# A recommendation tower on one core: which of the selected tables cover which batch tiles, and what ScalarE takes over

## The chip, the core and the metric

The kernel runs on one core of a Trainium2 chip. Five engines with queues of their own work side by side: TensorE (PE: matmuls, and its weight loads as PEld), VectorE (DVE), ScalarE (ACT), GpSimd (POOL) and SyncE (SP), the last two here for transfers. The metric is device time in microseconds (us) for one execution, lower is better.

## The reference, cut to what matters

For each of 512 samples one row is taken from each of 26 tables (128 wide); with the sample's own bottom vector that makes 27 features. Their pairwise products and the bottom vector go through three layers.

```python
e = jnp.stack([tbl_0[ids[:, 0]], tbl_1[ids[:, 1]], ..., tbl_25[ids[:, 25]]], axis=1)   # 512 x 26 x 128
all_emb = jnp.concatenate([bottom[:, None, :], e], axis=1)                             # 27 features
gram = jnp.einsum('bfd,bgd->bfg', all_emb, all_emb)
z = gram[:, TRIU_I, TRIU_J]                                                            # 351 pairs
h = jnp.concatenate([z, bottom], axis=1)
h = jnp.maximum(h @ W_top1 + b_top1, 0.0)     # 479 -> 512
h = jnp.maximum(h @ W_top2 + b_top2, 0.0)     # 512 -> 256
y = h @ W_top3                                # 256 -> 1
```

Fourteen of the tables have 1000 rows, the others 1250 to 125000.

## The kernel before

The batch is cut into four tiles of 128 samples, t = 0 to 3. `embT` holds the 27 features of all samples, transposed: 128 partitions by 512 samples by 32 slots, so that two neighbouring elements of one slot lie 32 elements apart. Slots 27 to 31 are padding.

**Two ways to get rows.** Rows of most tables are gathered: GpSimd issues one indirect DMA for each table and tile (L398), tile by tile, and TensorE transposes them four slots at a time (a "quad", `turn_quad`, L439; q20 is tile 2's quad 0). A gather for tile 2 or 3 waits until the quad of the tile two before has been turned. Eleven of the tables with 1000 rows (`ONEHOT`) can be *selected* instead: SyncE loads the whole table, ScalarE rounds it to a high part (`high_parts`, L814), VectorE makes the rest (`low_parts`, L692) and one-hot columns from the ids (`one_hot`, L687), and TensorE multiplies high and low part with them (`select`, L446 and L448: 16 matmuls for each table). The ids come to all partitions by a matmul with a selector (`sel`, L561) and two ScalarE copies (`less`, L803 and L804). The result of a table is moved into its slot of `embT` by ScalarE (`move_turned`, L640).

Of the eleven, the first nine are selected for all 512 samples in the main stage (o0 to o8). The tenth (o9) is selected in the stage for the first two tiles (`columns`, 256 samples). Step `l0` (`late`), behind tile 0's products, selects the tenth and the eleventh for tiles 2 and 3 (`LATE_TILES = 2`), and ScalarE moves both slots at once (`move_late`, L650). For tiles 0 and 1 the eleventh table is gathered, so they have 16 gathers each and tiles 2 and 3 have 15: 62.

**The rest.** `gram(t)` (L496) makes the pairwise products of a tile by 128 matmuls, with a pair of samples in each. VectorE and ScalarE move them into `pairs` in 20 and more small copies (L660, "pieces"; steps m). `CUTS` says how many pieces of tile 0 each engine moves in m00, before the late step's copy, and how many in m01, behind it: 20 for VectorE, 14 and 6 for ScalarE. `pairs` must be cleared before (`clear`, L706) and the padding slots set to zero (`pad`, L709; tile 0's by ScalarE at L796). Then come layer 1 (L505 and L509, relu on ScalarE at L823), layer 2 (L537) and layer 3 (L544) of a tile.

**What sets the order.** Each engine walks through one written list, in which o, q, g, m, l, a, b and c stand for select, quad, gram, move, late and the three layers:

```python
ORDER = """
    o0 o1 o2 q00 o3 q01 o4 r0 o5 q02 o6 q03 o7 q10 o8 q11 o9
    q12 q13 g0 m00 l0 m01 g1 m10 q20 q21 m11 q22 a00 a01 a02 q23 a03 g2 m2 b0 q30 a10 a11 a12 a13 c0 q31 b1 q32
    a20 a21 q33 c1 g3 m3 a22 a23 zt b2 f3 zh z1 z2 c2
"""
```

In `gram(t)` tile 0 waits for the moves up to o9, tile 1 for those up to q13. Tile 1 begins without the late copy and waits for it (`s_rest`) only ahead of the products that go to the bank in which the late results lie; tiles 2 and 3 wait for it at their start. `QUADS_BY_DVE` names the quads that VectorE moves; the others are ScalarE's. Before the stage VectorE makes the selectors of tables 3 to 10 (L715) and clears half of `pairs`.

Of the kernel before, what the change touches and what calls it, by code (L numbers as in the profile page):

```python
# [37 lines left out]
ONEHOT = 11  # L38
LATE_TILES = 2
HALVED = (0, 1)  # L40
# [5 lines left out]
EARLY = 2  # L46
FILLS = 3
ONEHOT_TABLES = [f for f in range(NTAB) if VOCAB[f] == TROWS][:ONEHOT]
GATHER_TABLES = [f for f in range(NTAB) if f not in ONEHOT_TABLES]
# [105 lines left out]
BEFORE = [max((m for m in range(n) if BANK[m] == BANK[n]), default=None) for n in range(len(TURNS))]  # L155
QUADS_BY_DVE = ("q12", "q20", "q22", "q30", "q31", "q32", "q33")
BY_DVE = [step == "quad" and f"q{t}{i}" in QUADS_BY_DVE for step, t, i in TURNS]
# [16 lines left out]
HEAD = 8  # L174
CUTS = {0: (20, 14), 1: (10, 10)}

# [20 lines left out]
def columns(k):  # L197

    return (0, LATE_TILES * P) if k == FULL - 1 else (0, B)

# [10 lines left out]
def build(nc, bottom, ids, ids_onehot, tables, w1_pairs, w1_bottom, b1, w2, b2, w3, out):  # L211
    ctx = ExitStack()
    with ctx:
# [45 lines left out]
        idb_ps = [all_ps[0:TP, IDB_BANK + n, :, :].rearrange("p n b -> p (n b)") for n in range(2)]  # L259
        late_ps = all_ps[:, LATE_BANK, :, :].rearrange("p (k t) b -> p k (t b)", k=2)  # L260

# [28 lines left out]
        s_lastquad = sem("s_lastquad")  # L290
        s_pad0 = sem("s_pad0")
        s_rest = sem("s_rest")
# [121 lines left out]
        def _(pe):  # L414
# [50 lines left out]
            def late():  # L465

                pe.wait_ge(s_less, ONEHOT)
                for k in range(FULL - 1, ONEHOT):
                    for c in range(CHUNKS // 2):
                        if k == FULL:  # L470
                            pe.wait_ge(s_lo, low_steps(k, c))
                            pe.wait_ge(s_pick, k * CHUNKS // 2 + c + 1)
                        first = LATE_TILES * P if k == FULL - 1 else 0
                        last = select(late_ps[:, k - FULL + 1, :], k, c, first, first + B - LATE_TILES * P)
                last.then_inc(s_late, 1)

            def gram(t):
                wait_turns(pe, last_turn(t) if t else turn("onehot", 0, FULL - 1))
                if t:
                    pe.wait_ge(s_pad, t)  # L480
                else:
                    pe.wait_ge(s_pad0, 1)
                if t == LAST:
                    pe.wait_ge(s_lastquad, 1)
                if t >= LATE_TILES:
                    pe.wait_ge(s_rest, 1)
                    pe.wait_ge(s_pairD, moved(DVE, t))
                    pe.wait_ge(s_pairA, moved(SCALAR, t))
                for m in range(PRODUCTS):
                    if t == 1 and m == LATE_BANK * IN_BANK:  # L490
                        pe.wait_ge(s_rest, 1)
                    b0 = t * P + m * PACK
                    at = m % IN_BANK * PAIR * NF
                    for left in (0, PAIR):
                        two = embT[:, b0 + left:b0 + left + PAIR, :]
                        last = nc.tensor.matmul(  # L496
                            product_banks(t)[left * SLOT:left * SLOT + PAIR_ROWS, m // IN_BANK, at:at + PAIR * NF],
                            two.rearrange("p b s -> p (b s)")[:, 0:PAIR_ROWS], two[:, :, 0:NF], start=True, stop=True)
                    if t == LAST and m == PRODUCTS // 2 - 1:
                        last.then_inc(s_half, 1)  # L500
                last.then_inc(s_gram, 1)
# [54 lines left out]
            def spread_ids(k):  # L556
                if k >= 2:
                    pe.wait_ge(s_less, k - 1)
                if k > AHEAD:
                    pe.wait_ge(s_sel, 2)  # L560
                nc.tensor.matmul(idb_ps[k % 2], sel[:, k, :], idval[:], start=True, stop=True).then_inc(s_idmm, 1)  # L561
# [62 lines left out]
        def move_turned(copy, n, step, t, i, done):  # L624
# [15 lines left out]
            copy(dst, src).then_inc(done, 1)  # L640

        def move_last_slots(copy):

            slots = quad_slots(*LAST_QUAD)
            copy(embT[:, LAST * P:B, slots[SPLIT_QUAD]:slots[-1] + 1],
                 all_ps[:, SECOND_BANK, SPLIT_QUAD:len(slots), :].rearrange("p s b -> p b s")).then_inc(s_lastquad, 1)

        def move_late(copy):
            width = ONEHOT - FULL + 1
            copy(embT[:, LATE_TILES * P:B, FULL:ONEHOT + 1],  # L650
                 late_ps[:, 0:width, :].rearrange("p k b -> p b k")).then_inc(s_rest, 1)

# [24 lines left out]
        def _(dve):  # L677
# [17 lines left out]
            def late_one_hot(begin, end):  # L695

                k = FULL
                dve.wait_ge(s_less, k + 1)
                dve.wait_ge(s_turn, turn("onehot", 0, FULL - 1) + 1)
                for c in range(begin, end):  # L700
                    nc.vector.tensor_scalar(pick[:, c, :, 0:LATE_TILES * P], idb[:, k % IDBS, :, LATE_TILES * P:B], rowid[:, c:c + 1],
                                            None, ALU.is_equal).then_inc(s_pick, 1)
# [10 lines left out]
            dve.wait_ge(s_ident, 1)  # L713
            def selectors(first, end):
                nc.vector.tensor_copy(sel[:, first:end, :],  # L715
                                      ident[:, first:end].unsqueeze(2).to_broadcast([P, end - first, TP])).then_inc(s_sel, 1)

            selectors(0, AHEAD + 1)
            dve.wait_ge(s_idrow, 16)
            dve.wait_ge(s_idzero, 1)  # L720
            nc.vector.tensor_copy(idval[0:ONEHOT].rearrange("o (t p) -> o t p", t=TILES),
                                  idrow[:].rearrange("o (p t) -> o t p", t=TILES)).then_inc(s_idval, 1)
            selectors(AHEAD + 1, ONEHOT)
            clear(0, PAIR_CHUNKS // 2)
            dve.wait_ge(s_rowid, 1)
# [5 lines left out]
            for step, t, i in STEPS:  # L731
# [22 lines left out]
                if step == "gram" and t == 0:  # L754
                    pad(1)
                    clear(PAIR_CHUNKS // 2, PAIR_CHUNKS)
                    dve.wait_ge(s_clear, PAIR_CHUNKS)
                if step == "gram" and t == 1:
# [32 lines left out]
        def _(act):  # L791
# [3 lines left out]
            nc.scalar.copy(scratch[:], zeros[:, 0:1])  # L795
            nc.scalar.copy(embT[:, 0:P, NF:SLOT], zeros[:, 0:P].unsqueeze(2).to_broadcast([P, P, SLOT - NF])).then_inc(s_pad0, 1)  # L796

# [29 lines left out]
            high_parts(0)  # L827
            less(1)
            high_parts(0, 1)
            less(2)  # L830
            high_parts(1)
            high_parts(1, 1)

            for step, t, i in STEPS:
# [4 lines left out]
                if step in ("bottom", "onehot", "quad"):  # L839
# [4 lines left out]
                    if step == "quad" and (t, i) == LAST_QUAD:  # L844
                        act.wait_ge(s_turn, n + 1)
                        move_last_slots(nc.scalar.copy)
                if step == "late":
                    act.wait_ge(s_late, 1)
                    move_late(nc.scalar.copy)
                if step == "move":  # L850
                    if t == 0:
                        act.wait_ge(s_clear, PAIR_CHUNKS)
                    if t == LAST:
# [76 lines left out]
```

## Time and profile before

| | |
|---|---|
| time, median of 3 runs (lowest to highest) | 107.86 us (107.77 to 107.87) |
| the profiled execution: time, span | 107.88 us, 106.1 us |
| TensorE busy, matmuls | 97.7 us (92%), 1034 matmuls |
| VectorE busy | 78.2 us (74%) |
| ScalarE busy | 71.3 us (67%) |
| GpSimd busy | 63.8 us (60%) |
| shares of the chain that ended last | POOL 31%, PE 25%, issue 12%, DVE 12%, ACT 11%, DMA 6% |

The span runs from the first instruction to the last; some 1.8 us of the execution lie around it. Of an engine the busy time counts what its instructions take, overlaps once. A matmul's duration includes the pipeline's depth, so the pace of matmuls is read from start to start. "Idle before" is the time in which an engine had nothing to do ahead of an instruction, and the releaser is what ended it. The chain is followed back from the last instruction; "issue" in it is time in which an engine waited for nothing that the profile shows.

### The profile page before, as it was taken

The page shows a single profiled execution, that of the slowest core. Times are in us where ns is not written, and L with a number is a line of the kernel's source. Part 1 is how long each engine was busy: PE and PEld are TensorE (multiplying, and loading weights), DVE is VectorE, ACT ScalarE, POOL GpSimd, SP SyncE. Part 2 cuts the span into 40 slices and gives each one's busy share as a digit, 9 for nine tenths or more (in the row PEclk, how much of TensorE's full clock was granted, in tenths as well). Part 3 has the DMA queues.
Part 4 walks back from the last instruction along what each step waited for, and adds up shares of the span by engine and source line. Part 5 has one row for each costly group of instructions (what it writes and reads, how often), then busy time and mean ns, then how long its engine had stood idle before and what let it go on. Part 6 is the DMA issues. An engine that isn't in the chain of part 4 may idle for free.

```text
span 106.1 us, 2672 instructions
## 1 busy us (share of the span) xinstructions
PE 97.7 (92%) x1034; PEld 83.9 (79%) x1034; DVE 78.2 (74%) x177; ACT 71.3 (67%) x173; POOL 63.8 (60%) x69
## 2 busy tenths in 40 slices
PE   5969999999999999991999989999999979989992
PEld 1338788888888888891999979889997959988991
DVE  5799999999969989989649889904984223885211
ACT  4866599899899896871248769954994232898121
POOL 3777777777787787777777777777777700000000
PEclk9999999999999999999999999999999999999999
DMA  1589999999784973556221227222222100000000
GB/s 29 178 212 241 233 260 230 243 250 215 221 199 113 256 229 53 143 114 185 56 56 49 56 58 240 57 66 56 56 49 53 49 25 6 0 9 0 0 0 1
DMA packets 6087, 12.05 MB, mean 114 GB/s; under 512 B 2040, under 2 KB 3052, under 8 KB 6074
## 3 DMA queue, kind: packets, MB, share of 16 engines
q1 hardware_dynamic: 4068, 7.79, 27.5%
q0 software_dynamic: 1984, 4.07, 16.7%
q8 instruction: 8, 0.13, 0.5%
q14 instruction: 5, 0.04, 0.1%
q10 hardware_dynamic: 22, 0.02, 0.1%
HBM read 11.87 MB, written 0.00 MB: 112 GB/s over the span
## 4 chain that ended last, share of the span: by engine, by line
POOL 31%; PE 25%; issue 12%; DVE 12%; ACT 11%; DMA 6%; DVEq 0%
POOL emb L398 31%; DVE pairs L660 10%; PE all_ps L496 9%; ACT pairs L660 9%; PE all_ps L509 6%; DMA emb<-in_tbl,idx 4%; PE all_ps L537 4%; PE all_ps L439 2%; DMA idx<-in_ids 2%; ACT h L823 2%; PE all_ps L612 2%; PE all_ps L505 1%; DVE embT L709 1%; DVE embT L640 1%; PE all_ps L551 1%
## 5 line engine op out<-in xcount | busy, mean ns | idle before, releaser
L398 POOL DMA_INDIRECT emb<-in_tbl,idx x62 | 63.0, 1016 | 20.1 <-issue 18.6
L446 PE MATMUL all_ps<-pick,hi 125*128 125x512 f32 (+1 forms) x96 | 34.6, 370 | 1.0 <-DVE lo L692 1.0
L448 PE MATMUL all_ps<-pick,lo 125*128 125x512 f32 (+1 forms) x96 | 33.9, 364 | 0.0
L660 DVE COPY pairs<-all_ps 27x128 f32<-27x128 f32 (+10 forms) x86 | 23.0, 267 | 10.4 <-PE all_ps L496 7.8
L687 DVE TENSOR_SCALAR pick<-idb,rowid 125x1024 fp32r<-125x1024 f32 x40 | 29.2, 762 | 1.8 <-PE all_ps L448 1.2
L660 ACT COPY pairs<-all_ps 27x128 f32<-27x128 f32 (+9 forms) x90 | 22.2, 247 | 11.4 <-PE all_ps L496 9.2
L446 PEld LDWEIGHTS all_ps<-pick,hi 125*128 125x128 f32 x96 | 18.1, 188 | 4.5 <-issue 1.5
L640 ACT COPY embT<-all_ps 128x512 f32<-128x512 f32 (+1 forms) x20 | 17.5, 945 | 5.9 <-PE all_ps L448 3.1
L448 PEld LDWEIGHTS all_ps<-pick,lo 125*128 125x128 f32 x96 | 18.1, 189 | 2.7
L509 PE MATMUL all_ps<-pairs,w1p 128*128 128x128 f32 x128 | 16.4, 275 | 0.0
L509 PEld LDWEIGHTS all_ps<-pairs,w1p 128*128 128x128 f32 x128 | 15.3, 192 | 0.0
L496 PEld LDWEIGHTS all_ps<-embT 128*59 128x59 f32 x512 | 14.2, 134 | 1.1 <-DVE embT L640 0.8
L692 DVE TENSOR_TENSOR lo<-raw,hi 125x512 fp32r<-125x512 f32 x22 | 14.9, 678 | 0.2 <-ACT hi L814 0.2
L496 PE MATMUL all_ps<-embT 128*59 128x54 f32 x512 | 14.7, 218 | 0.4 <-DVE embT L640 0.2
L814 ACT CAST hi<-raw 125x1024 fp32r<-125x1024 f32 (+1 forms) x13 | 11.9, 925 | 3.8 <-DMA raw<-in_tbl 3.1
L439 PE MATMUL all_ps<-ident,emb 128*128 128x128 f32 x62 | 9.5, 276 | 3.3 <-DMA emb<-in_tbl,idx 2.1
L439 PEld LDWEIGHTS all_ps<-ident,emb 128*128 128x128 f32 x62 | 7.1, 141 | 5.1 <-issue 4.2
L640 DVE COPY embT<-all_ps 128x512 f32<-128x512 f32 (+2 forms) x7 | 4.5, 648 | 4.8 <-PE all_ps L439 4.7
L803 ACT COPY idb<-all_ps 125x512 f32<-125x512 f32 x11 | 6.7, 610 | 0.4 <-PE all_ps L561 0.4
L804 ACT ACTIVATE idb<-all_ps 125x512 f32<-125x512 f32 x11 | 6.8, 616 | 0.0
L537 PE MATMUL all_ps<-h,w2s 128*128 128x128 f32 x48 | 6.2, 281 | 0.4 <-ACT h L823 0.3
L537 PEld LDWEIGHTS all_ps<-h,w2s 128*128 128x128 f32 x48 | 5.6, 191 | 0.9 <-ACT h L823 0.9
(43 smaller groups left out, 53.6 us busy)
## 6 DMA issues: line engine op xcount, KB each, us to landing
raw<-in_tbl SPq DMA_DIRECT2D x10, 448.0 KB
w1p<-in_w_pairs SPq DMA_DIRECT2D x4, 256.0 KB, 3.8
emb<-in_tbl,idx POOLq DMA_INDIRECT x62, 4.1
raw<-in_tbl SPq DMA_DIRECT2D x10, 52.0 KB
w2s<-in_w SPq DMA_DIRECT2D x1, 512.0 KB
raw<-in_tbl SPq DMA_DIRECT2D x2, 224.0 KB
bot<-in_bottom SPq DMA_DIRECT2D x1, 256.0 KB, 9.2
w1b<-in_w_bottom SPq DMA_DIRECT2D x1, 256.0 KB, 3.7
```

The source lines that it names most:

```text
L398: pool.indirect_dma_start(emb[:, t % 2, slot - FIRST_GATHERED, :], None, tables[f], bass.IndirectOffsetOnAxis(ap=idx[:, t, f:f + 1], axis= ...
L439: last = nc.tensor.transpose(all_ps[:, bank, k, :], emb[:, t % 2, slot - FIRST_GATHERED, :], ident[:])
L446: nc.tensor.matmul(acc, hi[:, k % SPLITS, chunk, :], pick[:, c, half, first:end], start=(c + half == 0), stop=False)
L448: last = nc.tensor.matmul(acc, lo[:, k % SPLITS, chunk, :], pick[:, c, half, first:end], start=False, stop=(chunk == CHUNKS - 1))
L496: last = nc.tensor.matmul(product_banks(t)[left * SLOT:left * SLOT + PAIR_ROWS, m // IN_BANK, at:at + PAIR * NF], two.rearrange("p b s -> ...
L509: last = nc.tensor.matmul(acc, w1p[:, c, n * P:(n + 1) * P], pairs[:, c, t * P:(t + 1) * P], start=False, stop=(c == PAIR_CHUNKS - 1))
L537: last = nc.tensor.matmul(h2_ps[:, n, :], w2s[:, k, n * P:(n + 1) * P], h1[:, t % 2, k, :], start=(k == 0), stop=(k == N1 - 1))
L640: copy(dst, src).then_inc(done, 1)
L660: copy(dst.rearrange("p g (k m) -> p g k m", k=BANKS)[:, :, banks], src.rearrange("p k m g -> p g k m")[:, :, banks]).then_inc(done, 1)
L687: nc.vector.tensor_scalar(pick[:, c], idb[:, k % IDBS], rowid[:, c:c + 1], None, ALU.is_equal).then_inc(s_pick, 1)
L692: nc.vector.tensor_tensor(half_chunks(lo[:, k % SPLITS], step), half_chunks(raw[:, k % RAWS], step), half_chunks(hi[:, k % SPLITS], step), ...
L814: nc.scalar.copy(split_chunks(hi[:, k % SPLITS], k, step), split_chunks(raw[:, k % RAWS], k, step)).then_inc(s_hi, 1)
```

## The change

`LATE_TILES` goes from 2 to 1. With it the eleventh table is selected for tiles 1 to 3 (384 samples) in the late step, and gathered for tile 0 alone: 16 gathers for tile 0 and 15 for each other, 61. The tenth table is selected for all samples in the stage, so the late step has one table left: 16 matmuls of 384 columns in place of 32 of 256, and one slot to move. `gram(1)` waits for that copy before its first product.

ScalarE takes from VectorE: the selectors of tables 3 to 10 (behind the second `less`), three of the four clears, tile 1's pad (behind q13's move) and the move of quad q12. In m00 it moves 9 pieces of tile 0 instead of 14, in m01 11 instead of 6.

```diff
-LATE_TILES = 2
+LATE_TILES = 1
+CLEARS = 3
-QUADS_BY_DVE = ("q12", "q20", "q22", "q30", "q31", "q32", "q33")
+QUADS_BY_DVE = ("q20", "q22", "q30", "q31", "q32", "q33")
-CUTS = {0: (20, 14), 1: (10, 10)}
+CUTS = {0: (20, 9), 1: (10, 10)}
 def columns(k):
-    return (0, LATE_TILES * P) if k == FULL - 1 else (0, B)
+    return 0, B
@@ TensorE, late()
+                k = FULL
                 pe.wait_ge(s_less, ONEHOT)
-                for k in range(FULL - 1, ONEHOT):
-                    for c in range(CHUNKS // 2):
-                        if k == FULL:
-                            pe.wait_ge(s_lo, low_steps(k, c))
-                            pe.wait_ge(s_pick, k * CHUNKS // 2 + c + 1)
-                        first = LATE_TILES * P if k == FULL - 1 else 0
-                        last = select(late_ps[:, k - FULL + 1, :], k, c, first, first + B - LATE_TILES * P)
+                for c in range(CHUNKS // 2):
+                    pe.wait_ge(s_lo, low_steps(k, c))
+                    pe.wait_ge(s_pick, k * CHUNKS // 2 + c + 1)
+                    last = select(late_ps, k, c, 0, B - LATE_TILES * P)
                 last.then_inc(s_late, 1)
@@ TensorE, gram(t)
                 if t >= LATE_TILES:
                     pe.wait_ge(s_rest, 1)
+                if t > 1:
                     pe.wait_ge(s_pairD, moved(DVE, t))
                     pe.wait_ge(s_pairA, moved(SCALAR, t))
                 for m in range(PRODUCTS):
-                    if t == 1 and m == LATE_BANK * IN_BANK:
-                        pe.wait_ge(s_rest, 1)
@@ move_late
-            width = ONEHOT - FULL + 1
-            copy(embT[:, LATE_TILES * P:B, FULL:ONEHOT + 1],
-                 late_ps[:, 0:width, :].rearrange("p k b -> p b k")).then_inc(s_rest, 1)
+            copy(embT[:, LATE_TILES * P:B, ONEHOT], late_ps).then_inc(s_rest, 1)
@@ VectorE
-            selectors(AHEAD + 1, ONEHOT)
-            clear(0, PAIR_CHUNKS // 2)
             dve.wait_ge(s_rowid, 1)
...
                 if step == "gram" and t == 0:
-                    pad(1)
-                    clear(PAIR_CHUNKS // 2, PAIR_CHUNKS)
-                    dve.wait_ge(s_clear, PAIR_CHUNKS)
+                    clear(CLEARS, PAIR_CHUNKS)
+                    dve.wait_ge(s_clear, PAIR_CHUNKS - CLEARS)
+                    dve.wait_ge(s_clearA, CLEARS)
@@ ScalarE
+            def pad(t):
+                nc.scalar.copy(embT[:, t * P:(t + 1) * P, NF:SLOT],
+                               zeros[:, 0:P].unsqueeze(2).to_broadcast([P, P, SLOT - NF])).then_inc(s_padA, 1)
+            def clear(first, end):
+                for c in range(first, end):
+                    nc.scalar.copy(pairs[:, c, :], zeros[:]).then_inc(s_clearA, 1)
...
             less(0)
             high_parts(0)
             less(1)
+            act.wait_ge(s_ident, 1)
+            selectors(nc.scalar.copy, AHEAD + 1, ONEHOT, s_selA)
             high_parts(0, 1)
             less(2)
+            clear(0, 1)
             high_parts(1)
             high_parts(1, 1)
+            clear(1, CLEARS)
...
+                if step == "gram" and t == 0:
+                    pad(1)
```

## Rows read from the trace of the kernel before

**Rows 1.** The page's 40 slices of the span: granted TensorE clock in tenths.

```profile
PEclk9999999999999999999999999999999999999999
```

**Rows 2.** Waits of all engines: engine, line, releaser; us in total, times, longest.

```profile
ACT hi L814 <- DMA raw<-in_tbl: 3.1, 3, 1.3
...
PE all_ps L439 <- DVE pairs L660: 0.7, 2, 0.5
```

**Rows 3.** The chain that ended last, in order of time: start us, us, what.

```profile
44.29 1.02 POOL emb L398
...
45.62 4.20 DMA emb<-in_tbl,idx
...
85.72 0.43 issue
86.15 0.64 PE all_ps L439 x4
...
87.43 0.10 issue
```

**Rows 4.** Gathers (line 398) between 83 and 84.5 us.

```profile
L398 POOL DMA_INDIRECT emb<-in_tbl,idx x2: 943/945/947, 82.3 to 83.5; - x2
...
DMA to landing us min/median/max: 2.5/2.5/2.6
```

**Rows 5.** Timeline of PE: start us, us, engine, line, operation, count, [idle before, releaser].

```profile
11.53 0.48 PE L446 MATMUL all_ps<-pick,hi 125*128 125x512 f32 x1
...
41.13 0.48 PE L446 MATMUL all_ps<-pick,hi 125*128 125x512 f32 x1
...
44.63 0.39 PE L448 MATMUL all_ps<-pick,lo 125*128 125x512 f32 x1
...
45.22 0.36 PE L446 MATMUL all_ps<-pick,hi 125*128 125x256 f32 x1
...
47.09 0.28 PE L448 MATMUL all_ps<-pick,lo 125*128 125x256 f32 x1
...
49.95 0.63 PE L439 MATMUL all_ps<-ident,emb 128*128 128x128 f32 x4 [2.13 <-DMA emb<-in_tbl,idx]
50.51 3.68 PE L496 MATMUL all_ps<-embT 128*59 128x54 f32 x128
54.11 0.39 PE L446 MATMUL all_ps<-pick,hi 125*128 125x256 f32 x1
...
58.14 3.68 PE L496 MATMUL all_ps<-embT 128*59 128x54 f32 x128
```

**Rows 6.** Timeline of ACT from the middle of the stage to gram 2.

```profile
27.76 1.14 ACT L640 COPY embT<-all_ps 128x512 f32<-128x512 f32 x1 [0.51 <-PE all_ps L448]
...
47.41 0.60 ACT L640 COPY embT<-all_ps 128x256 f32<-128x256 f32 x1 [0.64 <-PE all_ps L448]
...
54.28 3.89 ACT L660 COPY pairs<-all_ps 27x128 f32<-27x128 f32 x14 [2.94 <-PE all_ps L496]
58.25 0.61 ACT L650 COPY embT<-all_ps 128x512 f32<-128x512 f32 x1
...
68.50 0.71 ACT L640 COPY embT<-all_ps 128x512 f32<-128x512 f32 x1
```

**Rows 7.** Timeline of ACT in the first 18 us.

```profile
2.77 0.84 ACT L796 CAST embT<-zeros 128x640 f32<-128x640 bf16 x1
...
7.52 0.62 ACT L814 CAST hi<-raw 125x512 fp32r<-125x512 f32 x1 [0.94 <-DMA raw<-in_tbl]
...
12.48 1.05 ACT L814 CAST hi<-raw 125x1024 fp32r<-125x1024 f32 x1 [1.29 <-DMA raw<-in_tbl]
```

**Rows 8.** Timeline of DVE: start of the stage, and around gram 0.

```profile
8.17 0.69 DVE L692 TENSOR_TENSOR lo<-raw,hi 125x512 fp32r<-125x512 f32 x1 [0.24 <-ACT hi L814]
...
49.40 0.47 DVE L701 TENSOR_SCALAR pick<-idb,rowid 125x512 fp32r<-125x512 f32 x1
...
54.30 6.19 DVE L660 COPY pairs<-all_ps 27x128 f32<-27x128 f32 x20 [2.06 <-PE all_ps L496]
```

More of the change, by code:

```diff
@@ L259, in build @@
         idb_ps = [all_ps[0:TP, IDB_BANK + n, :, :].rearrange("p n b -> p (n b)") for n in range(2)]
-        late_ps = all_ps[:, LATE_BANK, :, :].rearrange("p (k t) b -> p k (t b)", k=2)
+        late_ps = all_ps[:, LATE_BANK, 0:TILES - LATE_TILES, :].rearrange("p t b -> p (t b)")
         def product_banks(t):
@@ L290, in build @@
         s_lastquad = sem("s_lastquad")
-        s_pad0 = sem("s_pad0")
+        s_padA = sem("s_padA")
+        s_selA = sem("s_selA")
+        s_clearA = sem("s_clearA")
         s_rest = sem("s_rest")
@@ L478, in gram @@
                 wait_turns(pe, last_turn(t) if t else turn("onehot", 0, FULL - 1))
-                if t:
-                    pe.wait_ge(s_pad, t)
+                if t < 2:
+                    pe.wait_ge(s_padA, t + 1)
                 else:
-                    pe.wait_ge(s_pad0, 1)
+                    pe.wait_ge(s_pad, t - 1)
                 if t == LAST:
@@ L559, in spread_ids @@
                 if k > AHEAD:
-                    pe.wait_ge(s_sel, 2)
+                    pe.wait_ge(s_selA, 1)
                 nc.tensor.matmul(idb_ps[k % 2], sel[:, k, :], idval[:], start=True, stop=True).then_inc(s_idmm, 1)
@@ L640, in move_turned, with selectors @@
             copy(dst, src).then_inc(done, 1)
+        def selectors(copy, first, end, done):
+            copy(sel[:, first:end, :],
+                 ident[:, first:end].unsqueeze(2).to_broadcast([P, end - first, TP])).then_inc(done, 1)
         def move_last_slots(copy):
@@ L700, in late_one_hot @@
                 for c in range(begin, end):
-                    nc.vector.tensor_scalar(pick[:, c, :, 0:LATE_TILES * P], idb[:, k % IDBS, :, LATE_TILES * P:B], rowid[:, c:c + 1],
+                    nc.vector.tensor_scalar(pick[:, c, :, 0:B - LATE_TILES * P], idb[:, k % IDBS, :, LATE_TILES * P:B], rowid[:, c:c + 1],
                                             None, ALU.is_equal).then_inc(s_pick, 1)
@@ L713, in _ @@
             dve.wait_ge(s_ident, 1)
[L714 to L718, printed above, removed]
+            selectors(nc.vector.tensor_copy, 0, AHEAD + 1, s_sel)
             dve.wait_ge(s_idrow, 16)
@@ L795, in _ @@
             nc.scalar.copy(scratch[:], zeros[:, 0:1])
-            nc.scalar.copy(embT[:, 0:P, NF:SLOT], zeros[:, 0:P].unsqueeze(2).to_broadcast([P, P, SLOT - NF])).then_inc(s_pad0, 1)
+            def pad(t):
[4 more added lines that the diff above has]
+                    nc.scalar.copy(pairs[:, c, :], zeros[:]).then_inc(s_clearA, 1)
+            pad(0)
             def less(k):
@@ L851, in _ @@
                     if t == 0:
-                        act.wait_ge(s_clear, PAIR_CHUNKS)
+                        act.wait_ge(s_clear, PAIR_CHUNKS - CLEARS)
+                        act.wait_ge(s_clearA, CLEARS)
                     if t == LAST:
```

## The prediction

> **What bounds the kernel now.** I read the granted clock first, then the waits, then the chain that ended last, then the timelines of each engine around the places that the chain names. The clock is the upper of its two levels (2.4 GHz, granted 1.0) in every slice [rows 1], the slice with TensorE's longest wait included, so every duration below is taken at that level. TensorE is busy for 92% of the span, so what can be gained lies in its few gaps. Two of these touch the change.
>
> The first is in the middle. TensorE stands idle for 2.13 us, released by a gather [rows 5]: quad q13 (tile 1) can't be transposed until its last table row lands, 4.20 us after the gather's issue at 45.62 [rows 3]. The chain runs through gathers up to that point. q13 stands ahead of tile 0's products in TensorE's order, so the whole second half starts when it is through, at 50.51 [rows 5].
>
> The second is late. q33 (tile 3's last quad) starts at 86.15 after 0.43 us that the chain calls issue [rows 3]. I read it as the last gather: that one starts at 83.5 and lands 2.5 to 2.6 us later [rows 4], so at 86.0 to 86.1, within 0.15 of the start. The bank that q33 needs and the eviction of q32 had long been free. Two shorter waits of the same kind (0.7 us together, ahead of q22 and q23) show as waits for VectorE [rows 2], though nothing those transposes need comes from it then. They don't reach the end: gram 2 waits for q23's eviction, which ScalarE takes up at 68.50 directly behind its last piece of tile 1 [rows 6], while TensorE had q23 ready before that.
>
> **One gather fewer.** Tile 1 now has 15 gathers, so q13's last one is the one before, issued 1.33 us earlier (44.29 instead of 45.62). With the same landing time [rows 3] it lands near 48.5 instead of 49.81. Tile 3's last gather moves from 83.5 to about 82.2 (82.3 is its forerunner's start) and lands at 84.8 [rows 4].
>
> **The tenth table at full width.** All 16 products of o9 take 512 columns instead of 256. Sixteen of 512 take 3.50 us from the first start to the last (41.13 to 44.63); sixteen of 256 take 1.87 (45.22 to 47.09) [rows 5]. So the last of o9 starts at 45.22 + 3.50 = 48.72 and ends 0.39 later at 49.11. That is 1.63 us more on TensorE. It fills most of the 2.13 us gap: q12 and q13 follow at 48.95 and 49.40 without waiting for the gather, and are through at 49.85.
>
> The next wait is then another. Gram 0 needs o9's eviction in embT. It starts at 49.15 and is now 512 wide. This eviction writes one slot in 32, and costs 1.14 us at 512 and 0.60 at 256 [rows 6]. It ends at 50.29. From an eviction's end to the first product of a gram took 0.10 to 0.11 us at gram 3 [rows 3], so gram 0 starts at 50.40, against 50.51: **0.11 us** gained of the 2.13, and TensorE idles some 0.5 us for an eviction instead. VectorE's pickers for table ten were already made at full width; nothing is added there.
>
> **The late part.** Before: 32 products of 256 columns, 4.03 us from the first (54.11) to gram 1's start (58.14) [rows 5], with an eviction of 512 elements into two neighbouring slots, 0.61 us from 58.25 [rows 6]. It ran beside gram 1, which needs that bank only for its last quarter. Now: 16 products of 384. No row has that width; half way between the two prices it is (3.50 + 1.87) / 2 = 2.69 us, bounds 2.4 and 3.0. Gram 0 ends at 50.40 + 3.60 = 54.00, the last late product starts at 56.69 and ends 0.33 later at 57.02, and ScalarE starts the eviction at 57.06. Its m00 list is cut to 9 pieces, at 3.89 / 14 = 0.28 each from 54.17 [rows 6]: free at 56.7, just before the result.
>
> This eviction is now on the path, as gram 1 waits for it before its first product. 384 elements into one slot: half way between 0.60 and 1.14, 0.87 us. If a single slot cost no more than two neighbouring ones (0.61 for 512 elements [rows 6]) it would be about 0.5, and at the price of 512 elements 1.14; these are the bounds. I take 0.87, since both one-slot rows lie on that line. Gram 1 starts at 57.06 + 0.87 + 0.11 = 58.04, against 58.14: **0.10 us** ahead in all. So the late part, with fewer columns, takes 4.04 us to gram 1's start as before: what its products save goes to an uncovered eviction.
>
> The rows show one-slot writes dearer than two-slot writes. The Trainium skill, SBUF — State Buffer, section "Door 1: The DMA port swizzle", says that consecutive accesses within one 16-byte line run at full bandwidth and that each crossing to a new line pays a penalty. By that rule every element of a one-slot write (128 bytes apart) pays, as in the sum; without it gram 1 would start at about 57.7. It speaks against this change, which turns the two-slot eviction into a wider one-slot one.
>
> **What moves to ScalarE.** At the start ScalarE idles 0.94 us before the second half of the first table (start 7.52), and 2.2 us in its two later waits for table data, the last 1.29 long (0.94 of the 3.1 taken off) [rows 2, 7]. The selectors (1000 elements, SBUF to SBUF) come into the first gap. A ScalarE cast of 1024 elements takes 1.05 us [rows 7] and the next can start 0.1 before its end, so they run from 6.46 and the next can start at 7.43 to 7.5: hidden by some hundredths. If their broadcast source costs what it costs in the pad copy (0.84 for 640 elements [rows 7], so up to 1.3 for 1000) the overhang is 0.2 us. It would pass on in full: the low part behind it starts at 8.17 after a wait for it, VectorE then has no gap up to the second table's first low part [rows 8], on which TensorE's start of that table at 11.53 hangs; from there it has no gap before q13 [rows 5]. I take 0, bounds 0 to 0.2. The first clear (about 0.6 us) lies in a gap of 0.9, the next two (1.2 with overlap taken off: 1.1) in the gap of 1.29. VectorE wins nothing by the 1.7 us that leave it, since it waited for ScalarE's first ids anyway.
>
> Before gram 0's results (54.17), ScalarE now has o9's eviction, q12's (0.71), q13's and pad 1 (0.84): free near 52.5, so hidden. VectorE was idle 2.06 us there [rows 8]. It starts the four late pickers 1.74 us later (49.15 for 47.41), and each, half as wide again as the 0.47 us of before [rows 8], costs at most 0.24 more: 2.7 in all. Against that stands q12's eviction that leaves it (0.71): 2.06 - 2.7 + 0.71 leaves about 0.1 us idle, and the pad and the clear that leave it as well come on top, so this is hidden too. After the late eviction ScalarE has 11 pieces left, to 57.93 + 3.1 = 61.0 [rows 6]; q20's transposes need them at gram 1's end, 58.04 + 3.60 = 61.64. Hidden, by 0.6 us. If that cover went, each further 0.28 us piece would count in full.
>
> **The sum.** 0.10 us at gram 1 carries unchanged through ScalarE's 21 pieces and two evictions to gram 2, and through the same engine's lists to the second layer of tile 1. Before q33 TensorE finishes the first-layer product at 85.72, now at 85.62; the gather has landed at 84.8. The 0.43 us goes: 0.10 + 0.43 = **0.53 us**. Everything from q33 to the last output is one chain (transposes, eviction, gram 3, pieces, layers) that the change doesn't touch. The profiled execution took 107.88 us with a span of 106.10; the new span is 105.57, 107.35 in all. The median of the runs shown is 107.86, 0.02 below the profiled one, so I predict 107.35.
>
> **The rivals.**
> (1) The second gap is not the gather but TensorE's own latency. Then only 0.10 us is won: 107.76. For it: the chain names no gather there. Against it: the landing fits to 0.15 us, and other quads follow a first-layer product without a gap. Chance 0.08.
> (2) The cover is thinner: selectors 0.1 to 0.2 over, late eviction at 1.14, or the 384 products at the upper bound, two of these together costing about 0.3: 107.65. Chance 0.14.
> (3) One-slot evictions cheaper at 384: 0.5 instead of 0.87, 106.98. Against it stand both one-slot rows. Chance 0.08.
> (4) Slower. The selectors on ScalarE read a broadcast source and write rounded values, and no row has this form. At twice the price, 2.0 us from 6.46, the second half of the first table starts at 8.4 instead of 7.52, and the 0.9 us passes through the gapless stage: 107.35 + 0.9 = 108.25. It ends above the time before once the selectors take over 1.7 us, and by more than 0.2% from 1.9 us on. Chance 0.09.
> (5) The diff does a thing other than it says: none that I can find; the 61 gathers follow from the slots.
>
> **How the numbers follow.** Forecast 0.61, with a range of its own of 107.15 to 107.55. What a measurement of this kernel can tell from no change is 0.2%, 0.22 us: faster is below 107.64, slower above 108.08. Faster: 0.61 + 0.08 + about half of (2), 0.76 less 0.02 for what I haven't seen, so 0.74. Slower: 0.09. Same: 0.17. The range reaches up past (1) and (2) and down to (3): 106.95 to 107.80.
>
> **What would show it.** Right: no wait before q13; some 0.5 us before gram 0, released by ScalarE's copy to embT; about 1 us between the last late product and gram 1, released by the late copy, itself 0.87 us long; gram 1 at 58.0; no gap before q33, and it starts near 85.6; last gather at 82.2. Wrong: ScalarE's second cast later than 7.6, o1 later than 11.6, a late copy of 0.5 or 1.1 us, a wait ahead of q20, or a gap that stays before q33.

## The result

The changed kernel takes 106.98 us (median of 18 executions, 106.88 to 107.56), the kernel before beside it 108.72 us (18 executions, 107.77 to 109.01). The ratio of the compared executions is 0.9935, with a 95% interval of 0.9917 to 0.9953. The profiled execution took 106.89 us with a span of 105.1, against 107.88 and 106.1: 1.0 us less, where 0.53 was forecast.

One thing has to be said for these numbers to be understood: TensorE's granted clock is part of them. In the comparisons below 44 of 84 executions of the kernel before show a mean granted clock of 0.984 instead of 1.000 and take 108.8 to 109.0 us (medians) instead of 107.1 to 107.8; of the changed kernel none does, in 30. The two medians, 1.74 us apart, hold both effects. By their times (108.70 to 109.01) 10 of the 18 executions of the kernel before belong to the longer kind; the other eight have a median of 107.87, so about 0.85 us of the 1.74 go with the clock and 0.89 do not. On one chip, at a clock of 1.000 on both sides, the medians are 107.66 and 107.01: 0.65 us, a ratio of 0.994. The first profile came from an execution at 1.000, and the 1.0 us between the two profiles is the difference of two single executions.

### The profile page after: what moved, and what is told of

The parts are those of the page before. It is cut to its first block, busy times and chain, and to the rows that moved or that the text cites. A ratio compares the mean times of both kernels' runs of the same rounds, so it can differ in the third digit from the quotient of the medians.

```text
span 105.1 us, 2638 instructions
## 1 busy us (share of the span) xinstructions
PE 98.3 (94%) x1017; PEld 83.9 (80%) x1017; DVE 75.6 (72%) x171; ACT 74.8 (71%) x179; POOL 61.3 (58%) x68
## 4 chain that ended last, share of the span: by engine, by line
PE 79%; ACT 14%; issue 2%; DMA 2%; DVE 2%
PE all_ps L449 19%; PE all_ps L451 19%; PE all_ps L496 12%; ACT pairs L662 9%; PE all_ps L509 9%; PE all_ps L537 6%; PE all_ps L442 4%; PE all_ps L561 3%; PE all_ps L551 3%; ACT embT L640 2%; PE all_ps L505 2%; PE all_ps L612 2%; ACT h L828 2%; DMA idrow<-in_ids_onehot 2%; ACT embT L653 1%
## 5 line engine op out<-in xcount | busy, mean ns | idle before, releaser
L401 POOL DMA_INDIRECT emb<-in_tbl,idx x61 | 60.5, 992 | 19.8 <-issue 18.0
L640 ACT COPY embT<-all_ps 128x512 f32<-128x512 f32 (+1 forms) x21 | 18.2, 947 | 6.3 <-PE all_ps L451 6.1
L449 PEld LDWEIGHTS all_ps<-pick,hi 125*128 125x128 f32 x88 | 16.5, 188 | 4.1 <-issue 0.9
L451 PEld LDWEIGHTS all_ps<-pick,lo 125*128 125x128 f32 x88 | 16.5, 188 | 3.0
L442 PE MATMUL all_ps<-ident,emb 128*128 128x128 f32 x61 | 8.9, 275 | 0.0
L640 DVE COPY embT<-all_ps 128x512 f32<-128x512 f32 (+2 forms) x6 | 3.8, 636 | 4.1 <-PE all_ps L442 4.1
```

The lines of the kernel that those rows point to most:

```text
L401: pool.indirect_dma_start(emb[:, t % 2, slot - FIRST_GATHERED, :], None, tables[f], bass.IndirectOffsetOnAxis(ap=idx[:, t, f:f + 1], axis= ...
L442: last = nc.tensor.transpose(all_ps[:, bank, k, :], emb[:, t % 2, slot - FIRST_GATHERED, :], ident[:])
L449: nc.tensor.matmul(acc, hi[:, k % SPLITS, chunk, :], pick[:, c, half, first:end], start=(c + half == 0), stop=False)
L451: last = nc.tensor.matmul(acc, lo[:, k % SPLITS, chunk, :], pick[:, c, half, first:end], start=False, stop=(chunk == CHUNKS - 1))
```

## The profile after

The page, changed kernel: TensorE's busy time and the granted clock of the 40 slices.

```profile
PE 98.3 (94%) x1017; PEld 83.9 (80%) x1017; DVE 75.6 (72%) x171; ACT 74.8 (71%) x179; POOL 61.3 (58%) x68
...
PEclk9999999999999999999999999999999999999999
```

Timeline of PE, changed kernel, around grams 0 to 3 (start us, us, line, operation, [idle before, releaser]).

```profile
44.71 0.60 PE L442 MATMUL all_ps<-ident,emb 128*128 128x128 f32 x4
45.07 0.48 PE L449 MATMUL all_ps<-pick,hi 125*128 125x512 f32 x1
...
48.59 0.39 PE L451 MATMUL all_ps<-pick,lo 125*128 125x512 f32 x1
48.82 1.04 PE L442 MATMUL all_ps<-ident,emb 128*128 128x128 f32 x8
50.15 3.68 PE L496 MATMUL all_ps<-embT 128*59 128x54 f32 x128 [0.29 <-ACT embT L640]
53.75 0.44 PE L449 MATMUL all_ps<-pick,hi 125*128 125x384 f32 x1
...
56.46 0.34 PE L451 MATMUL all_ps<-pick,lo 125*128 125x384 f32 x1
57.78 3.68 PE L496 MATMUL all_ps<-embT 128*59 128x54 f32 x128 [0.98 <-ACT embT L653]
...
68.90 3.68 PE L496 MATMUL all_ps<-embT 128*59 128x54 f32 x128 [1.02 <-ACT embT L640]
...
84.25 1.06 PE L509 MATMUL all_ps<-pairs,w1p 128*128 128x128 f32 x8
85.14 0.60 PE L442 MATMUL all_ps<-ident,emb 128*128 128x128 f32 x4
```

Against [rows 5]: the 2.13 us wait ahead of q13 is gone (q12 and q13 are one run of eight transposes at 48.82), and two waits for ScalarE's copies have come, 0.29 us at gram 0 and 0.98 at gram 1. The third wait shown, 1.02 us ahead of gram 2, costs nothing against before: q23 is turned 1.28 us earlier (66.13 for 67.41), while ScalarE's copy of it starts only 0.40 earlier (68.10 for 68.50). Gram 0 and gram 1 both start 0.36 us earlier (50.51 and 58.14 before), gram 2 0.41, q33 1.01 (86.15 in [rows 3]), with no gap ahead of it.

Timelines of ACT and, behind it, POOL, changed kernel.

```profile
6.51 1.04 ACT L643 CAST sel<-ident 128x1000 fp32r<-128x1000 f32 x1
7.42 0.65 ACT L819 CAST hi<-raw 125x512 fp32r<-125x512 f32 x1
...
49.01 2.24 ACT L640 COPY embT<-all_ps 128x512 f32<-128x512 f32 x3 [2.40 <-PE all_ps L451]
...
56.84 0.80 ACT L653 COPY embT<-all_ps 128x384 f32<-128x384 f32 x1 [0.43 <-PE all_ps L451]
```

```profile
2.94 1.17 POOL L401 DMA_INDIRECT emb<-in_tbl,idx  x1 [1.54 <-DMA idx<-in_ids]
...
44.14 1.02 POOL L401 DMA_INDIRECT emb<-in_tbl,idx  x1 [0.30 <-issue]
...
80.80 0.94 POOL L401 DMA_INDIRECT emb<-in_tbl,idx  x1 [0.30 <-issue]
```

The selectors cost ScalarE 1.04 us and fit the gap of [rows 7]. The 32nd gather, which is the last of tile 1 before and the first of tile 2 now, starts at 44.14 (45.62 before, [rows 3]) and the last at 80.80, 2.7 us earlier than in [rows 4], of which one gather fewer explains 1.3. Something made the whole queue faster.

## The experiments

Medians are given for executions at a mean clock of 1.000; "k of n" counts those at 0.984. On chip A the kernel before takes 107.66 to 107.75 in this sense (measured three times), on chip B 107.11. On B that median stands between two groups: six of nine executions took 106.91 to 107.26, three 107.71 to 108.06; on A 3 of 31 took less than 107.2. No profile caught the kernel before below 107.8, and why it is sometimes that short stays open.

| kernel | chip | us | at 0.984 | ratio to before, 95% |
|---|---|---|---|---|
| changed kernel, again | A | 107.01 | 0 of 12 | 0.9894 (0.9852 to 0.9935) |
| before, idle matmuls in the wait | A | 107.69 | 0 of 12 | 0.9953 (0.9915 to 0.9991) |
| moves only | B | 106.54 | 0 of 6 | 0.9938 (0.9916 to 0.9959) |
| moves only, again | A | 106.47 | 0 of 6 | 0.984 (0.978 to 0.990) |
| before, start moves only | A | 106.64 | 0 of 7 | 0.9895 (0.9858 to 0.9932) |
| tables only | B | 107.57 | 0 of 12 | 1.0025 (0.9993 to 1.0058) |
| changed, start on VectorE | B | 107.09 | 0 of 12 | 0.9989 (0.9956 to 1.0021) |
| changed, copy of o9 cut | A | 107.56 | 0 of 12 | 0.9922 (0.988 to 0.9964) |
| changed, late copy cut | A | 106.93 | 0 of 6 | 0.9864 (0.9806 to 0.9922) |
| changed, both cut | A | 107.19 | 0 of 6 | 0.990 (0.984 to 0.996) |
| both cut, pads early | A | 106.83 | 0 of 6 | 0.9871 (0.9805 to 0.9937) |
| moves only, pads early | A | 106.75 | 0 of 10 | 0.9925 (0.9891 to 0.9959) |
| changed, 14 pieces first | A | 107.98 | 7 of 12 | 1.003 (0.9974 to 1.0085) |
| changed, 20 pieces first | A | 109.73 | 1 of 2 | 1.0259 (1.0149 to 1.0369) |

The ratios measured together share their executions of the kernel before, and on chip A most of these include both clocks; so kernels are best compared by the medians, on one chip.

### Which half does it

**The kernel before, once more.** 

> The kernel before, unchanged, for one more look. Its runs lie in two groups, near 107.9 and near 108.8 us, while those of the changed kernel lie between 106.9 and 107.6. Theory Q (the gather queue): the kernel before hangs on its queue of gathers, which takes 0.9 us longer in some executions; if this run falls near 108.8, its 32nd gather starts 0.8 us or more later than 45.6 us and q13 with it. Rival (a late transfer at the end or the start of the stage): the 32nd gather starts at 45.6 in either group.

108.22 us with a clock of 1.000: neither group. Its 32nd gather starts 0.32 us later than in the first profile (45.94), q13 follows (50.28 against 49.95), and the wait is 2.14 us again. The queue carries such differences to the end (0.34 us here). What separates the two groups this execution doesn't tell; the clock is tried below.

**The moves alone.** Tables, gathers and cuts as before; selectors, three clears, pad 1 and q12's eviction on ScalarE. Cut from the difference to the changed kernel:

```diff
-LATE_TILES = 1
+LATE_TILES = 2
-CUTS = {0: (20, 9), 1: (10, 10)}
+CUTS = {0: (20, 14), 1: (10, 10)}
```

> The half of the change that moves work to ScalarE (selectors, three clears, tile 1's pad, q12's eviction), with the tables as before: 62 gathers, the tenth and eleventh late for tiles 2 and 3, 14 pieces ahead of the late copy. Theory Q: the first gathers are slower while VectorE runs its copies and fills at the start (1.74 us for the first one, 1.17 in the changed kernel), so the queue moves forward by 0.6 to 1.5 us, q13 lands near 48.3 to 49.2 instead of 49.8, and the time falls by 0.6 to 1.5 us (ratio 0.986 to 0.994). Rival C (mere cover, my prediction): VectorE wins nothing by what leaves it; ratio 1.000, within 0.002.

> The kernel with only the moves to ScalarE, again, now beside the changed kernel. In the profiles its gram 2 starts 0.6 us earlier (68.28 against 68.90) and q33 0.14 later, so if its gathers run as in the first look it is level with the changed kernel or up to 0.4 us faster. If the 61st gather and the tenth table's place are what the change lives on, it is slower by 0.4 or more.

106.54 us on chip B and 106.47 on A, where it is 0.54 less than the changed kernel. Rival C, which was my prediction, has fallen. Timeline of POOL, then of PE, second run of this kernel.

```profile
2.98 1.17 POOL L401 DMA_INDIRECT emb<-in_tbl,idx  x1 [1.58 <-DMA idx<-in_ids]
...
44.28 1.02 POOL L401 DMA_INDIRECT emb<-in_tbl,idx  x1 [0.30 <-issue]
```

```profile
48.42 0.63 PE L442 MATMUL all_ps<-ident,emb 128*128 128x128 f32 x4 [0.61 <-DMA emb<-in_tbl,idx]
...
68.05 3.68 PE L500 MATMUL all_ps<-embT 128*59 128x54 f32 x128 [0.23 <-DVE embT L644]
...
84.73 0.63 PE L442 MATMUL all_ps<-ident,emb 128*128 128x128 f32 x4 [0.28 <-issue]
```

q13 comes at 48.42, though the queue still has all its 62 gathers, and the wait for it is 0.61 us. Gram 0 then starts 1.2 us earlier than in the changed kernel (48.98 for 50.15), q33 only 0.41 (84.73 for 85.14), since here it waits for the last of the 62.

**The start alone.** From the kernel before, only the selectors and two clears go to ScalarE.

```diff
-            selectors(AHEAD + 1, ONEHOT)
-            clear(0, PAIR_CHUNKS // 2)
@@ ScalarE, from behind the second `less` on
+            act.wait_ge(s_ident, 1)
+            nc.scalar.copy(sel[:, AHEAD + 1:ONEHOT, :],
+                           ident[:, AHEAD + 1:ONEHOT].unsqueeze(2).to_broadcast([P, ONEHOT - AHEAD - 1, TP])).then_inc(s_selA, 1)
...
+            nc.scalar.copy(pairs[:, 0, :], zeros[:]).then_inc(s_clearA, 1)
...
+            nc.scalar.copy(pairs[:, 1, :], zeros[:]).then_inc(s_clearA, 1)
```

> The kernel before with nothing changed but the start: VectorE's selectors of tables 3 to 10 and two clears are made by ScalarE. Theory Q: this alone shortens the first gather from 1.74 to 1.17 us and pulls the queue forward, so the 32nd gather starts at 44.3 to 44.8 instead of 45.6, q13 with it, and the upper-clock executions come down from 107.7 to 106.5 to 106.8; TensorE's wait ahead of q13 falls below 1.3 us, so no execution shows 0.984. If the kernel with all moves gained by the later ones (tile 1's pad, the clears behind the stage, q12's eviction), this one stays at 107.7 with half of its executions at 0.984.

106.64 us, 0 of 7 at 0.984, the 32nd gather at 44.28: theory Q's numbers. This piece of the change wins nearly all that the moves win (106.47), and more than the whole change (107.01). Timeline of POOL in this kernel, and behind it POOL and DVE in the kernel before, whose first gather runs beside the second selector copy and the clears.

```profile
2.98 1.17 POOL L400 DMA_INDIRECT emb<-in_tbl,idx  x1 [1.59 <-DMA idx<-in_ids]
4.46 0.94 POOL L400 DMA_INDIRECT emb<-in_tbl,idx  x1 [0.30 <-issue]
```

```profile
2.88 1.74 POOL L398 DMA_INDIRECT emb<-in_tbl,idx  x1 [1.48 <-DMA idx<-in_ids]
4.93 1.14 POOL L398 DMA_INDIRECT emb<-in_tbl,idx  x1 [0.30 <-issue]
```

```profile
2.98 0.66 DVE L715 CAST sel<-ident 128x1000 fp32r<-128x1000 f32 x1
3.70 1.03 DVE L706 MEMSET pairs<- 128x512 f32 x2
```

**The tables alone, and the changed kernel with its start undone.** 

> The other half: 61 gathers, tenth table at full width in the stage, eleventh late for tiles 1 to 3, 9 pieces ahead of the late copy; all selectors, the clears, pad 1 and q12's eviction stay on VectorE. Both theories: TensorE and the uncovered evictions bound the middle, q33 no longer waits, and the time is that of the changed kernel within 0.2 us (ratio 0.992, as the other kernel's profile gives 1.0 us off). If the moves are needed, for instance because VectorE is late with the pickers of table eleven, the late part starts later than gram 0's end and the gain is smaller.

> The changed kernel with the selectors and all four clears back on VectorE (two at the start, two behind the stage), pad 1 and q12's eviction still on ScalarE. Theory Q: the first gather takes some 1.7 us again and the queue runs 0.6 to 1.5 us later, but nothing waits for it now, so the time is the changed kernel's (about 107.0) and only the start of the last gather moves, from 80.8 to 81.4 to 82.2. Rival C: the gathers don't move either (80.8), and the time is 107.0 too. If ScalarE's selectors cost the stage something (its start moved from 11.53 to 11.60), it is 0.07 faster than the changed kernel.

Tables only: 107.57, where the changed kernel was expected to be matched within 0.2 us. Against the kernel before the interval (0.9993 to 1.0058) shows no difference, though the wait for q13's gather is gone. Timelines of DVE and ACT in that kernel show why it gains nothing.

```profile
52.50 0.69 DVE L640 COPY embT<-all_ps 128x512 f32<-128x512 f32 x1
53.26 0.59 DVE L711 MEMSET embT<- 128x640 f32 x1
53.91 1.02 DVE L708 MEMSET pairs<- 128x512 f32 x2
54.97 6.19 DVE L662 COPY pairs<-all_ps 27x128 f32<-27x128 f32 x20
```

```profile
54.97 2.47 ACT L662 COPY pairs<-all_ps 27x128 f32<-27x128 f32 x9 [3.89 <-DVE pairs L708]
```

The late pickers start with o9's later end, and what stands behind them on VectorE (q12's eviction, a pad, two clears) ends 0.6 us after gram 0's results: both engines begin their pieces late. In the table half these moves are cover, as forecast. With pad 1 and q12's eviction on ScalarE the time is 107.09, 0.48 less on the same chip. There the first gather takes 1.74 us again and the last starts at 82.22, while the end hardly moves (span 105.3 against 105.1): in the changed kernel the gathers have ceased to matter but for 0.41 us ahead of q23, which gram 2 doesn't see.

### The clock

**Idle matmuls in the wait.** Before q13's wait for its gather, in the kernel before:

```diff
+                if (t, q) == (1, 3):
+                    for _ in range(5):
+                        nc.tensor.matmul(<late bank>, zeros[:, 0:P], zeros[:], start=True, stop=True)
                 pe.wait_ge(s_gather[t][q], 16 * len(slots))
```

> The kernel before with five idle matmuls of zeros (about 1.1 us) ahead of q13, in TensorE's 2.13 us wait for the last gather of tile 1. In the runs so far, about half of the executions of the kernel before and of the one with 14 pieces ahead of the late copy (whose longest wait is 2.00 us) show a mean granted clock of 0.984 and are 1.2 to 1.6 us longer; none of the kernels with waits of at most 1.2 us does. Theory K (the wait of 2 us lets TensorE's clock fall for a stretch in some executions): with the wait cut to about 1 us no execution shows 0.984, and all lie in the lower group, within 0.2 us of its fast executions. Rival: the lower clock comes from something else in these kernels (a property of the chip or of the stage ahead), and about half of the executions still show it.

0 of 12 at 0.984, beside 11 of 22 of the kernel before measured with it, and 107.69 against 107.66 us: the matmuls of zeros change nothing else. Timeline of PE in this kernel; the wait is 0.94 us.

```profile
49.99 0.65 PE L443 MATMUL all_ps<-ident,emb 128*128 128x128 f32 x4 [0.94 <-DMA emb<-in_tbl,idx]
```

**More pieces ahead of the late copy.** `CUTS = {0: (20, 14)...}` and `(20, 20)` in the changed kernel.

> The changed kernel with 14 pieces of tile 0 ahead of the late copy instead of 9. ScalarE is then free for the late copy 5 x 0.27 = 1.4 us later than 56.4, at 57.8 instead of 56.84: gram 1 starts 0.95 us later and the time is 0.95 us up (107.9). If the late copy could hide beside gram 1 as it did in the kernel before, the time would be that of the changed kernel.

> The changed kernel with all 20 pieces of tile 0 ahead of ScalarE's late copy. ScalarE is free for the copy at 53.95 + 20 x 0.27 = 59.4 instead of 56.84, so gram 1 starts at 60.3 and TensorE waits 3.5 us for it. Theory K (a long wait lets TensorE's clock fall): most or all executions show a mean granted clock below 1, the profile shows a slice at a lower level behind 57 us with matmuls at half pace, and the time is 2.5 us (the wait) plus 1.2 to 1.6 us above the changed kernel: 110.7 to 111.2. Rival (the clock has another cause): granted clock 1.000 and 109.5.

14 pieces: TensorE waits 2.00 us ahead of gram 1, 0.97 us are lost at a clock of 1.000 (107.98), and 7 of 12 executions stand at 0.984 with a median of 109.56. 20 pieces: 3.69 us of wait, and this profile caught the fall. Timeline of PE, then the windows of that kernel (stretch; busy of PE, PEld, DVE, ACT, POOL; granted clock; DMA share, GB/s).

```profile
60.50 5.24 PE L496 MATMUL all_ps<-embT 128*59 128x54 f32 x128 [3.69 <-ACT embT L653]
```

```profile
57.00:60.30 3.30, 0.00 (x0) 0.00 (x0) 2.84 (x11) 3.07 (x10) 2.60 (x3) 1.00 0.23 60
60.30:62.00 1.70, 1.50 (x42) 1.53 (x44) 1.18 (x2) 0.05 (x1) 1.17 (x2) 0.77 0.15 39
62.00:63.00 1.00, 1.00 (x26) 1.00 (x24) 0.00 (x0) 0.00 (x0) 0.92 (x1) 0.50 0.23 66
63.00:64.00 1.00, 1.00 (x26) 1.00 (x24) 0.00 (x0) 0.00 (x0) 0.69 (x2) 0.50 0.21 66
64.00:65.00 1.00, 1.00 (x33) 1.00 (x30) 0.00 (x0) 0.00 (x0) 0.69 (x2) 0.68 0.12 29
65.00:66.00 1.00, 1.00 (x30) 0.94 (x27) 0.22 (x1) 0.15 (x1) 0.70 (x2) 1.00 0.22 53
```

The clock is granted in full through the 3.69 us without a matmul and for the first 0.6 us of gram 1 (the stretch from 60.30 to 62.00 has a mean of 0.77), then stands at its lower level (0.50, 1.2 GHz) from about 61.2 to 64.6 us. Gram 1 takes 5.24 us instead of 3.68. The page's mean clock of this execution is 0.984, the same number that the longer executions of the kernel before carry, and the other execution of this kernel, at 1.000, took 1.54 us less. That in the kernel before the fall hangs on its wait for q13 follows from the idle matmuls; no profile caught it there.

### The uncovered copies

**Each cut in two.** Tile 0's 128 columns of o9 first, with a semaphore of their own for gram 0; tile 1's 128 of the late table first, for gram 1.

```diff
+                if i == FULL - 1:
+                    copy(embT[:, 0:P, 1 + i], src[:, 0, :]).then_inc(s_nine, 1)
+                    first = P
@@ move_late
+            for first, end in ((P, 2 * P), (2 * P, B)):
+                copy(embT[:, first:end, ONEHOT], late_ps[:, first - P:end - P]).then_inc(s_rest, 1)
```

> The changed kernel, but ScalarE moves the tenth table's first 128 samples (tile 0) by a copy of their own, and gram 0 waits for that one alone. If the one-slot eviction of 512 (1.09 us in the changed kernel's chain) is what gram 0 waits for, its wait goes: TensorE goes from q13 (issued up to 49.7) straight to gram 0, which starts 0.4 us earlier, and the time falls by 0.3 to 0.4 us against the changed kernel (106.6). If gram 0 waited for something else, nothing moves.

> The changed kernel, but the late copy is cut in two: tile 1's 128 samples first, then 256; gram 1 starts after the first and waits for the second ahead of its last quarter. The wait of 0.98 us ahead of gram 1 shrinks by about 0.4 (0.80 us of copy become 0.39), and the time falls by 0.4 (106.6), if ScalarE's 11 pieces behind it stay hidden ahead of q20. If the 0.2 us that the second copy adds to ScalarE's list reaches gram 2, it is 0.2 to 0.3.

> Both cuts together: 0.7 to 0.8 us off the changed kernel (106.2) if both waits lie on one path and nothing takes their place; the last gather would then land some 1.2 us before q33 needs it. If the queue of gathers comes back as the bound, a gap ahead of q33 shows and the gain ends at about 0.4.

The places came out as expected, the end didn't. Gram 0 starts at 49.74 in the first (50.15) without a wait, gram 1 at 57.41 in the second (57.78), and gram 2 at 69.14 and 68.81 (68.90). In the second, gram 2 is released by VectorE: its list from gram 0's end on has no gap left but 0.20 us. Timeline of DVE in that kernel.

```profile
54.00 6.19 DVE L665 COPY pairs<-all_ps 27x128 f32<-27x128 f32 x20 [1.27 <-PE all_ps L498]
60.39 1.27 DVE L714 MEMSET embT<- 128x640 f32 x2 [0.20 <-issue]
61.69 3.09 DVE L665 COPY pairs<-all_ps 27x128 f32<-27x128 f32 x10
```

Gram 1 ended at 61.1; VectorE comes to its pieces at 61.69, behind the pads. In the first, TensorE loses 0.40 us inside gram 1, between its 98th and 99th matmul, with no releaser in the trace, and again in the kernel of the next paragraph, but not in the one with both cuts alone; its cause stays open, and so does the wide spread of the first kernel's times (106.6 to 107.9). Both cuts together took 107.19 instead of the 106.2 expected.

**Both cuts, and the pads of tiles 2 and 3 ahead of the late pickers.** 

> The changed kernel with both copies cut (tile 0's part of the tenth table first, tile 1's part of the eleventh first) and the two pads of tiles 2 and 3 moved ahead on VectorE, into its 2.2 us of idle time at the end of the stage. Reading of the two single cuts: each takes 0.36 to 0.41 us off the start of gram 1, but gram 2 does not follow, since VectorE's list from gram 0's end to gram 2 (20 pieces, two pads, 19 pieces, two evictions) has no gap left. With 1.27 us of pads out of it, gram 1 starts near 57.0 (57.78 in the changed kernel), gram 2 near 68.1 (68.90), and the time falls by 0.7 to 0.8 us to 106.2. If instead q23's gather sets gram 2, it stays at 68.5 or later and the gain is 0.3.

106.83, gram 1 at 56.91 as expected, but with the 0.40 us stall in it, and gram 2 at 68.68. It gives 0.2 of the 0.7 to 0.8 expected.

**The moves only, pads early.** 

> The kernel with the moves only, and the pads of tiles 2 and 3 put ahead on VectorE into its idle time at the end of the stage. In the kernel with moves only VectorE has no gap from gram 0's end to gram 2; 1.27 us of pads leave that list, so gram 2 is set by ScalarE and starts 0.1 to 0.2 earlier (67.9). q33 still waits for the last gather (landing 84.7), so the end doesn't move: 106.4 to 106.5. If it falls to 106.2 or lower, q33 was not set by the gather.

106.75, not better than without (106.47). q33 starts at 84.96 behind the last gather, started at 82.41: there the queue sets the end.

The version that beats both kernels is the moves with the tables as before: 106.47 us, 0.5% below the changed kernel on the same chip.

## Why the prediction missed, point by point

**The clock: wrong step, and the largest.** I read 1.0 in every slice of one execution, "the slice with TensorE's longest wait included", and took every duration at that level. That holds for about half of the executions (40 of 84). In the others the wait of 2.13 us costs a further 1.1 us behind it (chip A). The change removes that wait, so the median falls by 1.74 us, not 0.53; about 0.85 of it is this term, which the sum put at nothing. The 106.98 measured is also, to the hundredth, the number of rival (3), whose mechanism the trace refutes (below): that is chance.

**"VectorE wins nothing by the 1.7 us that leave it": true of VectorE, wrong for the kernel.** I asked who waits for VectorE and didn't ask whom it disturbs. GpSimd's first two gathers became 0.77 us shorter, and the 32nd starts 1.5 us earlier. In the changed kernel this is spent on nothing, since one gather fewer had already taken the queue off the path; by itself it is worth 1.1 us on chip A (106.64 for 107.75). The halves of the change are two remedies for one wait, and the second brings uncovered evictions with it.

**The gap before q33: right mechanism, mis-sized.** It was the gather: over six traces q33 starts 2.5 to 2.7 us behind the last gather's start (83.51 to 86.15, 83.84 to 86.52, 83.59 to 86.20, 82.69 to 85.28, 82.41 to 84.96, 82.18 to 84.73), and rival (1) falls. But what went is 0.60 us. The 0.43 of [rows 3] is counted from the modelled end of the matmul before, while a following matmul starts 0.17 ahead of that end: 84.25 + 0.89 = 85.14 above.

**Gram 0: 0.36 us instead of 0.11.** The wait for o9's eviction was named rightly. Its size was off in three terms: o9 starts 0.15 earlier, mostly because q10 has three slots to transpose instead of four (0.11), which I had not counted; the eviction's end and the start behind it came 1.14 us after 49.01, where I had 1.25 after 49.15.

**The late part: right.** 16 products of 384 columns take 2.71 us from first to last start (forecast 2.69), the copy 0.80 (0.87), and gram 1 waits 0.98 (about 1). So rival (2) falls with its terms, the selectors' below included. The gain at gram 1 is that at gram 0, as forecast. Rival (3) falls. The cuts give a one-slot copy of 128 elements 0.39 us, beside 0.60, 0.80 and 1.09 for 256, 384 and 512; so it grows steadily, and two slots side by side stay cheaper (0.61 for 512). This agrees with the rule of the Trainium skill, SBUF — State Buffer, section "Door 1: The DMA port swizzle", that was weighed there.

**The selectors: right.** 1.04 us and the next cast at 7.42, earlier than before (7.52): rival (4) falls. The second table starts at 11.60 on TensorE (11.53 before), right at the sign set for "wrong", but the stage as a whole starts 0.07 later too (7.38 for 7.31). Gram 2 gains 0.41, 0.05 more than gram 1, and everything behind q33 is rigid, as said.

So between the two profiles 0.41 + 0.60 = 1.01 us, forecast 0.10 + 0.43.

## What to carry to other kernels

Look at the granted clock of many executions, not of one profile: here a wait of some 2 us on TensorE cost a further 1.1 to 1.6 us behind its end, in about half of the executions. Before a queue is shortened, ask what slows its entries; here moving two fills and a copy away from its start did more than taking an entry out. When a change has two halves that relieve the same wait, run each alone: the second may only bring its price.

## What the runs showed of the hardware

**A granted clock that depends on a wait, in some executions.** Kernels whose longest wait of TensorE was 2.00 or 2.13 us showed the mean of 0.984 in 7 of 12 and 44 of 84 executions; those with 1.2 us at most in none of 125. Five idle matmuls in the wait of the kernel before were enough to remove it (0 of 12). The Trainium skill, TensorE: Matmul & The Clock Gate, section "Part 1: The HAM clock gate (the "warmup" mystery)", says that the throttled clock is the default and that activity releases it. The trace behind the 3.69 us wait agrees in that the clock came back to 1.00 while matmuls ran; it fell only after they had started again.

**Gathers are slower beside some of VectorE's work.** The first gather took 1.72 to 1.74 us in the five traces in which VectorE ran the second selector copy and the fills beside it, and 1.14 to 1.17 in the twelve others. The Trainium skill, GPSIMD Engine Reference, section "8. Key points", says that GpSimd shares its SBUF interfaces with VectorE, with contention from VectorE instructions in a two-port mode or with two SBUF inputs. The longer gathers fit that, though no trace shows an instruction's mode, and which of the copy and the fills does it was not tried. Of the 1.48 us by which the 32nd gather of the changed kernel is ahead, 0.77 come from the first two. Most of the rest comes from two single gathers in the stage: the 21st took 1.33 to 1.40 us in the same five traces and 0.96 to 0.97 in the twelve, the 27th 1.43 to 1.44 and 1.01 to 1.03. Why they come with the first ones stays open.
